# A stacked LSTM kernel on one core: the sums of a chunk's output made ahead of its last state, and outputs added to X from PSUM by VectorE alone

**Trace summary.** The page is one execution under the profiler, slowest core; times in us unless marked ns, Lnnn a source line. Parts: engine busy times, 40 slices in busy tenths (PEclk is TensorE's granted clock), DMA queues, the critical chain, the costliest instruction groups (busy, mean ns, idle before and its releaser), DMA issues.

```text
span 549.9 us, 10009 instructions
## 1 busy us (share of the span) xinstructions
PE 503.4 (92%) x3464; PEld 434.2 (79%) x3464; DVE 427.7 (78%) x918; ACT 352.6 (64%) x573; POOL 170.3 (31%) x179
## 2 busy tenths in 40 slices
PE   3788999999999999999979999999999999999653
PEld 3577888888888888888867778889999888888533
DVE  3866787778877788776783788888888888788896
ACT  2445866668666686767757777777766577656241
POOL 2434424454344543541110012111121212233473
PEclk9999999999999999999998999999999999999975
DMA  7323000000000000000000000000000000000134
GB/s 216 102 81 92 2 2 1 2 0 0 0 0 0 0 0 0 0 0 1 2 1 0 2 0 1 1 0 2 1 1 1 2 0 1 0 1 20 58 95 134
DMA packets 18778, 11.29 MB, mean 21 GB/s; under 512 B 662, under 2 KB 17724, under 8 KB 18748
## 3 DMA queue, kind: packets, MB, share of 16 engines
q1 hardware_dynamic: 17052, 10.03, 6.3%
q10 hardware_dynamic: 1696, 0.87, 0.6%
HBM read 6.70 MB, written 4.19 MB: 20 GB/s over the span
## 4 chain that ended last, share of the span: by engine, by line
PE 62%; DVE 20%; ACT 8%; issue 6%; DMA 2%; POOL 1%; DVEq 0%; ACTq 0%; SPq 0%; POOLq 0%
PE ps L900 19%; PE ps L838 10%; PE ps L747 7%; PE ps L758 6%; DVE arena L1220 4%; DVE S_hi L1214 3%; PE ps L851 3%; DVE arena L1201 3%; PE ps L779 3%; PE ps L795 3%; PE ps L856 2%; ACT arena L587 2%; PE ps L942 2%; DVE arena L1191 2%; PE ps L769 2%
## 5 line engine op out<-in xcount | busy, mean ns | idle before, releaser
L601 ACT ACTIVATE arena<-ps,bias 128x512 f32<-128x512 f32 (+1 forms) x207 | 120.8, 626 | 38.3 <-PE ps L900 36.8
L565 ACT ACTIVATE arena<-ps 128x512 f32<-128x512 f32 (+1 forms) x112 | 85.5, 790 | 50.0 <-PE ps L758 42.3
L545 POOL TENSOR_TENSOR arena<-arena 128x512 f32<-128x512 f32 (+1 forms) x36 | 44.1, 1225 | 168.1 <-ACT arena L601 168.1
L900 PE MATMUL ps<-H_hi,W_hi 128*128 128x512 f32 (+2 forms) x207 | 76.0, 367 | 6.5 <-DVE S_lo L1216 5.1
L900 PE MATMUL ps<-H_lo,W_hi 128*128 128x512 f32 (+2 forms) x207 | 75.2, 363 | 0.0
L900 PE MATMUL ps<-H_hi,W_lo 128*128 128x512 f32 (+2 forms) x207 | 75.0, 362 | 0.0
L838 PEld LDWEIGHTS ps<-arena 128*128 128x128 f32 x512 | 64.1, 191 | 12.6 <-issue 8.4
L747 PE MATMUL ps<-ident,arena 128*128 128x128 f32 x384 | 54.6, 291 | 17.7 <-DVE arena L1220 7.8
L504 POOL TENSOR_TENSOR veps<-mv,eps 128x4 f32<-128x4 f32 x32 | 11.7, 365 | 187.0 <-DVE mv L1070 187.0
L838 PE MATMUL ps<-arena 128*128 128x33 f32 x512 | 63.5, 269 | 3.5 <-ACT arena L565 2.1
L747 PEld LDWEIGHTS ps<-ident,arena 128*128 128x128 f32 x384 | 46.1, 150 | 21.1 <-issue 9.3
(11 more groups left out here) (106 smaller groups left out, 1021.0 us busy)
## 6 DMA issues: line engine op xcount, KB each, us to landing
X<-in_x_dram SPq DMA_DIRECT2D x16, 256.0 KB, 2.8
out_dram<-X SPq DMA_DIRECT2D x14, 256.0 KB, 2.3
out_dram<-X ACTq DMA_DIRECT2D x2, 256.0 KB, 3.1
arena<-in_L_gnn_W_dram ACTq DMA_DIRECT2D x1, 128.0 KB, 3.0
wg<-in_L_gnn_Wg_dram ACTq DMA_DIRECT2D x2, 64.0 KB, 2.3
bg_rows<-in_L_gnn_bg_dram SPq DMA_DIRECT2D x6, 0.5 KB
wv<-in_L_gnn_W_dram ACTq DMA_DIRECT2D x1, 64.0 KB, 3.2
adj_sb<-in_adj_dram SPq DMA_DIRECT2D x1, 64.0 KB, 3.3
```

What stands on the lines that cost most here:

```text
L545: g_.tensor_tensor(ig[:, it.buf, 0:w], sig_i[:, it.buf, 0:w], tanh_g[:, it.buf, 0:w], ALU.mult)\
L565: a_.activation(to, psum, func).then_inc(ready, 1)
L601: a_.activation(to[:, it.buf, 0:w], ps[:, 4 * it.par + j, 0:w], func, bias=bias[:, col:col + 1])\
L900: l = mm(o, wt, v, start=m == 0, stop=m == len(terms) - 1)
```

**Old kernel.**

- median of 3 runs: 554.71 us (551.59 to 556.43)
- the profiled execution: 551.66 us, of which the span is 549.9 us
- TensorE busy: 503.4 us (92%)
- VectorE busy: 427.7 us (78%)
- ScalarE busy: 352.6 us (64%)
- GpSimd busy: 170.3 us (31%)
- the chain that ended last: PE 62%, DVE 20%, ACT 8%, issue 6%

**Computes.**

```python
for p in range(1, MAX_SKIP + 1):            # MAX_SKIP = 4
    nw = Tv // p
    wins = h[:, :nw * p, :].reshape(Bv * nw, p, Hd)
    last = _lstm_last(Wih[p - 1], Whh[p - 1], bih[p - 1], bhh[p - 1], wins)   # p steps
    idx = jnp.arange(nw) * p + (p - 1)
    h = h.at[:, idx, :].set(last.reshape(Bv, nw, Hd))
...
x = x + h
```

**Patch.**

1. `H_hi + H_lo` of a chunk is made before the chunk's last state exists (`add_parts`, L1219 of the changed kernel). It is spread over earlier items by the table `PARTS`, two groups behind an item's cell as a rule, four behind (3,2). It is no longer permuted: it is written into `h_sums` as it lies.
2. The last state of every chunk is no longer split into `H_hi` and `H_lo`. It is written as a product, in two halves of two groups, straight over each fourth token of `h_sums` (`final_state`, L1236).
3. TensorE's transposes read `h_sums` with a stride (batch first out of "(n b)": one element of 4 bytes in each 16), where before they read packed columns.
4. ScalarE's copy and GpSimd's addition are gone. For all chunks VectorE adds PSUM to X (`add_output`, L1246).
5. OUT0 and OUT1 stand earlier in the list, which now ends (3,0) (1,3) OUT0 (2,2) (3,1) (2,3) OUT1 (3,2) (3,3) OUT2 OUT3.
6. The item two behind OUT0 or OUT1 overwrites the banks that VectorE reads, so TensorE waits there for `out_ready` (`it.reuse`).

The diff, cut to its core:

```diff
-        if t != OUT:
-            done_at[p, t, chunk] = steps_before + 1
...
+        it.follows = int(bool(all_made) and all_made[-1].t == OUT)
+        if len(all_made) > 1 and all_made[-2].t == OUT:
+            it.reuse = (all_made[-2].chunk + 1) * (BATCHES[p] // BATCHES[1])
...
                 if 0 <= d - t < CHUNKS[p]:
                     straight(p, t, d - t)
+                    if p == MAX_SKIP and CHUNKS[p] <= d < last_diagonal and d - t == CHUNKS[p] - 1:
+                        straight(p, OUT, d - CHUNKS[p])
...
-            if p == MAX_SKIP and CHUNKS[p] <= d < last_diagonal:
-                straight(p, OUT, d - CHUNKS[p])
...
-        return it.n * 4 + (j + 1 if it in early else j - 3)
+        return it.steps * 4 + (j + 1 if it in early else j - 3 + 4 * it.follows)
...
-                if it and it.t == OUT and it.chunk < CHUNKS[MAX_SKIP] - 1:
-
-                    for j in range(OUT_GROUPS):
-                        g = it.chunk * OUT_GROUPS + j
-                        pool.wait_ge(gate_acts, gates_read(it, j + 1))
-                        xg = X[:, g * GB:(g + 1) * GB, :]
-                        g_.tensor_tensor(xg, xg, h_out[:, j, :].rearrange("p (b d) -> p b d", b=GB), ALU.add)\
-                            .then_inc(x_added, 1)
...
-                    act.wait_ge(gate_sums, it.n * 4 + (j + 1))
-                    a_.activation(h_out[:, j, :], ps[:, 4 * it.par + j, :], ACT.Copy).then_inc(gate_acts, 1)
+                if prev.t != OUT:
+                    tanh(prev)
...
+                if it.reuse:
+
+                    pe.wait_ge(out_ready, it.reuse)
                 if it.t == OUT:
...
-                        pe.wait_ge(h_sum, it.chunk * OUT_GROUPS + (j + 1))
-                        h = finished(it.chunk, j)
-                        transposed(ps[:, 4 * it.par + j, :], h.rearrange("p (b n) -> p b n", b=GB))\
+                        pe.wait_ge(h_sum, 2 * it.chunk + 1 + j // HALF)
+                        transposed(ps[:, 4 * it.par + j, :], by_token_batch_first(h_sums[:, it.chunk % 2, j, :]))\
                             .then_inc(gate_sums, 1)
...
+            def add_parts(chunk, groups):
+
+
+                p = MAX_SKIP
+                dve.wait_ge(steps, done_at[p - 1, p - 2, 2 * chunk + 1])
+                for j in groups:
+                    at_ = slice((chunk * OUT_GROUPS + j) * GT, (chunk * OUT_GROUPS + j + 1) * GT)
+                    v_.tensor_tensor(h_sums[:, chunk % 2, j, :], H_hi[:, at_].bitcast(F32), H_lo[:, at_].bitcast(F32),
+                                     ALU.add).then_inc(parts_added, 1)
+
+
+            PARTS = {(0, 0): (0, (0, 1)), (1, 0): (0, (2, 3)), (0, 1): (1, (0, 1)), (1, 1): (1, (2, 3)),
+                     (2, 2): (2, (0, 1)), (3, 1): (2, (2, 3)), (3, 2): (3, (0, 1, 2, 3))}
+
+            def final_state(it):
+
+                w = width(it.p)
                 dve.wait_ge(gate_acts, gates_read(it, 4))
                 dve.wait_ge(tanhs, it.steps + 1)
...
+                dve.wait_ge(parts_added, (it.chunk + 1) * OUT_GROUPS)
+                o, c = as_tokens(sig_o[:, it.buf, 0:w], it), as_tokens(tanh_c[:, it.buf, 0:w], it)
+                to = last_tokens(h_sums[:, it.chunk % 2])
+                for m in range(2):
+                    part = slice(m * HALF, (m + 1) * HALF)
+                    v_.tensor_tensor(to[:, part], o[:, part], c[:, part], ALU.mult).then_inc(h_sum, 1)
+                dve.wait_ge(h_sum, 2 * it.chunk + 2)
+                v_.memset(released[:, 0:1], 0.0).then_inc(h_f_ready, 1)
+
+            def add_output(it, js):
+
+                for j in js:
+                    g = it.chunk * OUT_GROUPS + j
+                    dve.wait_ge(gate_sums, it.n * 4 + (j + 1))
+                    xg = X[:, g * GB:(g + 1) * GB, :]
+                    v_.tensor_tensor(xg, xg, batches(ps[:, 4 * it.par + j, :]), ALU.add).then_inc(out_ready, 1)
```

More of the change, by code:

```diff
@@ L69, in gnn_block, with __init__ @@
     class Item:
-        def __init__(self, p, t, chunk, n, par, buf, slots, later, steps, needs, ahead, waits):
+        def __init__(self, p, t, chunk, n, par, buf, slots, later, steps, splits, needs, ahead, waits):
+            self.splits = splits
+            self.follows, self.reuse = 0, 0
             self.needs, self.ahead = needs, ahead
@@ L132, in gnn_block @@
                     assert all(it.needs + r * it.ahead >= rounds[r][m].needs for r in range(LOOPED[p]))
-                    assert all(it.needs + r * it.ahead < rounds[r][m].steps for r in range(LOOPED[p]))
+                    assert all(it.needs + r * it.ahead < rounds[r][m].splits for r in range(LOOPED[p]))
                 segments.append((LOOPED[p], rounds[0]))
@@ L609, in visit @@
                     return
-                outputs = range(OUT_GROUPS) if it and it.chunk < CHUNKS[MAX_SKIP] - 1 else range(0)
-                for j in outputs:
-                    if prev.t != OUT and j == (OUT_GROUPS - 1 if is_last(prev) else 0):
-                        tanh(prev)
-                    act.wait_ge(gate_sums, it.n * 4 + (j + 1))
-                    a_.activation(h_out[:, j, :], ps[:, 4 * it.par + j, :], ACT.Copy).then_inc(gate_acts, 1)
+                if prev.t != OUT:
+                    tanh(prev)
             def read_hT(psum, count, par):
@@ L732, in _ @@
             walk(act, visit)
-            for j in range(1, OUT_GROUPS, 2):
-                act.wait_ge(out_ready, j + 1)
-                g = GROUPS - OUT_GROUPS + j
+            for g in range(GROUPS - OUT_GROUPS + 1, GROUPS, 2):
+                act.wait_ge(out_ready, g + 1)
                 act.dma_start(out[g * GB:(g + 1) * GB, :, :].rearrange("b n d -> n b d"),
@@ L1238, in whole @@
-            def whole(it):
-                dve.wait_ge(steps, it.steps + 1)
-                for j in range(OUT_GROUPS):
-                    if it.chunk == CHUNKS[MAX_SKIP] - 2:
-                        add_parts(it.chunk + 1, j).then_inc(most_ready, 1)
-                    if it.chunk:
-                        dve.wait_ge(x_added, (it.chunk - 1) * OUT_GROUPS + j + 1)
-                    add_parts(it.chunk, j).then_inc(h_sum, 1)
+                dve.wait_ge(parts_added, (it.chunk + 1) * OUT_GROUPS)
@@ L1249, in visit @@
             def visit(it, prev):
-                if prev and prev.t != OUT and is_last(prev):
-                    last_state(prev)
-                    return
+                out = it and it.t == OUT
+                first = HALF if out and it.chunk == CHUNKS[MAX_SKIP] - 2 else 0
+                if first:
+                    add_output(it, range(first))
                 if prev and prev.t != OUT:
-                    state(prev)
-                    if not (it and it.t == 0):
-                        split(prev)
@@ L1258, in visit @@
-                if it and it.t != OUT:
-                    cell_part(it)
-                if prev and prev.t != OUT:
-                    if it and it.t == 0:
-                        split(prev)
-                    if prev.p == MAX_SKIP and prev.t == prev.p - 1:
-                        whole(prev)
-                if it and it.t == OUT and it.chunk == CHUNKS[MAX_SKIP] - 1:
-                    for j in range(OUT_GROUPS):
-                        g = it.chunk * OUT_GROUPS + j
-                        dve.wait_ge(gate_sums, it.n * 4 + (j + 1))
-                        xg = X[:, g * GB:(g + 1) * GB, :]
-                        v_.tensor_tensor(xg, xg, ps[:, 4 * it.par + j, :].rearrange("p (b d) -> p b d", b=GB), ALU.add)\
-                            .then_inc(out_ready, 1)
+                    if is_final(prev):
+                        final_state(prev)
+                    else:
+                        state(prev)
+                        if not (it and it.t == 0):
+                            split(prev)
@@ L1274, in last_iteration @@
+                if it and not out:
+                    cell_part(it)
+                if prev and prev.t != OUT and it and it.t == 0 and not is_final(prev):
+                    split(prev)
+                if it and it.p == MAX_SKIP and (it.t, it.chunk) in PARTS:
+                    add_parts(*PARTS[it.t, it.chunk])
+                if out:
+                    add_output(it, range(first, OUT_GROUPS))
             def last_iteration(k):
```

70 lines of the change are left out of this document (29 added, 41 removed).

**Predicted.** VectorE was taken to bound the kernel's end. TensorE's work to 520.62 us and the tail gave 531.7; plus 1.5 for early additions, 533.2 against 549.9, 16.7 us less: 538.0 from the median, range 534.3 to 543.5.

**After the run.** Faster: a run takes 3.1% less time than it did.

| | before | changed |
|---|---|---|
| median of 4 runs | 555.57 us (551.59 to 556.67) | 538.81 us (533.72 to 539.95) |
| ratio | | 0.9693, 95% interval 0.9613 to 0.9774 |
| profiled execution | 551.66 us, span 549.9 | 539.53 us, span 537.7 |

The account below looks back on a forecast made before the run.

Parts of the forecast that it names:

- the stretch: From the first matmul behind p = 3's last gap to the span's end; predicted 16.7 us less.
- anchor to (1,0), later than before: From the first matmul behind p = 3's last gap to (1,0): 1.5 us longer (1.2 to 2.0).
- T: The last gate sum, that of (3,3), forecast at 520.62 us before the early additions' 1.5 us.
- TensorE as the bound to T: After (1,0), TensorE runs without gaps at clock 1.00; from 501.92 us its work takes 18.70 us.
- VectorE keeps up: From 488.9 us to T, five items and two outputs: VectorE needs 30.8 us of 31.7.
- Rival 2: Between OUT0 and T VectorE stays the bound, needing 33 to 35 us; end 1.5 to 3 us later, 540.3; chance 0.19.
- The early additions: Two additions ahead of the state of (0,0) delay TensorE's (1,0) by 1.5 us, straight to the end.
- rival 3: Early additions paid twice, (1,1) waiting as well as (1,0): another 1 to 1.5 us, 539.3; chance counted with the forecast.
- The strided read: TensorE's transposes in the OUT items read with a stride: taken as 0, with 4.8 us in all kept in range.
- rival 1: In the OUT items the strided read costs 4.8 us in all, giving 542.8; chance 0.25.
- The tail: Behind T, VectorE's chain ends at 531.5 us and eight stores at 531.6; both limits meet, taken as 531.7.
- Rival 4: The gap at (1,0) drops the clock to 1.2 GHz, 5.7 us more per item; slower than before; chance 0.02.

Follow-up runs that it names:

- Experiment 1: Changed kernel with the additions of chunks 0 and 1 moved behind (1,1), (2,0), (1,2) and (2,1); stretch 93.04 us, time 536.21 us, ratio 0.9715.
- experiment 6: Changed kernel with the rows of chunk 2 left unwritten, so four of the last eight stores are missing; stretch 93.37 us.
- `sums_alone`: Changed kernel with outputs in the old order, chunks 0 to 2 again copied by ScalarE and added by GpSimd; stretch 101.25 us.
- experiment 11: Changed kernel plus four GpSimd additions into an unread scratch tile at each of OUT0 to OUT2; stretch 96.8 us.
- experiment 8: Changed kernel in its own order, but for chunks 0 to 2 ScalarE copies PSUM and GpSimd adds to X; stretch 98.25 us.

**Why the prediction was right.**

538.0 us was predicted and 538.81 measured; the stretch was to shrink by 16.7 us and shrank by 16.66. By its steps, which could each have been wrong:

| step | predicted | measured |
|---|---|---|
| anchor to (1,0), later than before | +1.5 us (1.2 to 2.0) | 7.28 - 6.16 = +1.12 |
| (1,0) to T | 75.32 us | 526.65 - 450.88 = 75.77 |
| T to the end | 11.08 us | 537.7 - 526.65 = 11.05 |
| anchor to the end | 94.06 us | 94.10 |

- **TensorE as the bound to T.** Right, from the rows: no wait, the clock at 1.00. The excess of 0.45 us is two strided OUT items at 0.16 and 0.13 spread over the rest. It and the 0.38 us by which (1,0) came earlier than forecast nearly cancel: that the stretch came out within 0.04 us is luck, and so is part of the agreement in time, as the changed kernel's four executions lie from 533.72 to 539.95 us.
- **VectorE keeps up.** Right, and with more room than I gave it. I had 0.9 us left over five items; it waits 1.0 to 1.3 us before most cells. Two half products took 0.76 us, not 1.0; additions 0.60 each from start to start, not 0.69; and the 1.0 us of blocking that I charged to each item came at one of the five (a split of 1.66 us at 506.31), since GpSimd's product mostly falls where VectorE waits anyway (492.74 to 494.03 us, and VectorE's cell at 494.11). OUT0's additions end at 500.56 and (3,1) begins at 502.14 us: 1.6 us to spare where I had 1.1, so the new wait costs nothing. Rival 2 did not come. One reading behind this step was wrong: the block of 6.89 us did not lie wholly beside GpSimd's additions to X, which ended at 511.49, but only for its first 3.1 us. Nothing in the sum rests on it.
- **The early additions.** The gap is where I said, and smaller than the 1.5 us that I took. The two additions took 1.20 us from start to start. I had allowed 0.3 for more of GpSimd's product in the way, but that product stretches one instruction in either kernel: before it was the split (1.02 us at 443.50), now the state (1.40 at 448.24), and the split behind it is short again. Experiment 1 shows that the whole 1.1 us is theirs. Nothing more came at (1,1), and rival 3 did not come. (The 5.0 us that I gave VectorE for an item there is not the sum of my own terms, 1.4 + 1.9 + 1.0 = 4.3; the forecast does not use it.)
- **The strided read.** I took 0 and kept 4.8 us in the range; it is 0.16 us an item on the path. So rival 1 is real and less than a tenth of its size (2.0 us an item): the weight load grows by half, 141 to 208 ns, but it lies beside the matmuls (what is left of it is 0.16 us on sixteen, 10 ns each). The rule that I set against my own value (the Trainium skill, Advanced Engine Details and Errata, SBUF Cachelines) was right in kind and, with ScalarE's 0.5 us as its price, far too dear for this reader.
- **The tail.** Both limits did meet: 11.05 us. VectorE's part was too long (last addition's end at T + 6.5, not T + 7.3) and the stores' right; experiment 6 shows that the stores are the later by 0.7 us. The 3.57 us that I took from the kernel before, from the last addition to the end, held four stores' traffic already; here it was 4.55 us.
- **The clock.** Rival 4's condition was not met at 1.15 us, and at 1.87 neither; at 2.34 and 2.35 it was. Its price is some 1.6 us and not the three items that would have made the change a loss.

Where the 16.66 us come from, each share from one execution: the sums ahead of the last state 110.76 - 101.25 = 9.5; VectorE in place of ScalarE and GpSimd 98.25 - 94.10 = 4.15; the earlier outputs 2.5. Together 16.2, and 0.5 are left for their interplay. The clock is in these shares too and is not priced by itself: the sixteen transposes of OUT3 took 3.64 us at 0.50 before and 3.66 in `sums_alone`, against 2.16 us where VectorE and TensorE kept up.

The prediction had named GpSimd's "harm beside their own length" and had put no figure on it by itself; that harm is part of the gain which the count of removed instructions doesn't show. Of the 4.15 us, 1.5 are there when OUT2 starts, and GpSimd's mere presence in experiment 11 brings nearly the same (1.4). The other 2.6 us are the way of OUT2's first group through ScalarE's queue and GpSimd's longer addition (experiment 8). The 2.7 us of experiment 11 as a whole are no part of the 4.15: the rest of them is VectorE's last state beside GpSimd, which in `pool_adds` was already done when GpSimd began. How the 1.5 us divide into slower instructions on VectorE and the queue on GpSimd stays open.

**What to carry to other kernels.**

Before an elementwise job is given to GpSimd because VectorE is full, look at what VectorE does beside it: if it reads SBUF alone, the job is paid on both engines, and taking it back from PSUM on VectorE can be cheaper (four additions, 2.47 us against 5.1 to 6.9). Make whatever of a last step does not need its result ahead of it, but put it where TensorE has queued work: the same pair of additions cost 1.1 us at (0,0) and nothing at (1,1). Where stores run back to back to the end, look at what releases the first of them, not the last. And if a large early variation makes spans incomparable, measure from an event ahead of the change.
